# Four graph layers on one core: weight products of the middle layers moved ahead of their tables and into the gathering

## What was changed

- Before stage 2: the columns of W1 are centred (the column's mean over the features is taken off), so that the row's mean drops out of the product. PE turns and multiplies the raw tiles of `X` while DVE still adds the partial sums. When 1/std is known, DVE and ACT scale half of the products each by 1/std times `dis`; that is table g0.
- A "duo" is two tiles. In stages 2 and 3 the next layer's turns and products are put behind the batches 195 to 207: `closed_duos(q)` lists the duos that must be complete after batch q whatever the graph is, one after batch 195 and two after each later one. Copies and scalings go to DVE.
- ACT applies gelu and the scale by `dis` as it evicts a bank. The bias enters with the own row, as bias times the root of `deg`, on DVE in the first 13 batches (`own_rows`).
- `gcn(2)` is gone: the product by W3 is in table g2; `X` enters stage 4 with the own row, and the row statistics are taken in batches 196 to 207.
- The normalising of `X` and the addition of b3 are done in batches 20 to 69 of stage 2.
- Tables are stored four tiles to a DMA, 13 DMAs.

```diff
+        def safe_duos(q):
+
+            tiles = min(T, max(0, (q + 1) * BATCH - B + 1))
+            return tiles // 2 if tiles < T else ND
+
+        def closed_duos(q):
+            return range(safe_duos(q - 1), safe_duos(q))
...
+            def store_tiles(name, buf, g):
+                t0, t1 = 4 * g, min(T, 4 * g + 4)
+                sp.dma_start(table[name][t0 * P:t1 * P, :].rearrange("(t p) d -> p t d", p=P),
+                             buf[:, t0 * D:t1 * D].rearrange("p (t d) -> p t d", d=D)).then_inc(sm("tables_written"), 16)
...
+            for l, name in enumerate(("g1", "g2")):
+                relay(2 + l)
+                for g in range(GS):
+                    sp.wait_ge(sm("gcn_rows"), l * ND + min(ND, 2 * g + 2))
+                    store_tiles(name, H, g)
...
+                for t in duo(i):
+                    last = turn(bank[4 + i % 2][:, t % 2 * D:(t % 2 + 1) * D], tile(X, t))
...
+            def gcn_turn(l, d):
+                pe.wait_ge(*evicted(2 + l, min(T, 2 * d + 2)))
+                if d >= 2:
+                    pe.wait_ge(sm("gcn_aT"), l * ND + d - 1)
+                for t in duo(d):
+                    last = turn(bank[4 + d % 2][:, t % 2 * D:(t % 2 + 1) * D], tile(H, t))
+                last.then_inc(sm("gcn_turned"), 1)
...
+            def next_table(l):
+                def after(q):
+                    for d in closed_duos(q):
+                        gcn_turn(l, d)
+                    for d in closed_duos(q - 1):
+                        gcn_product(l, d)
+                return after
...
-            gcn(0)
-            arm(3)
-            sum_pairs(3)
-            gcn(1)
-            arm(4)
+            for l in range(2):
+                sum_pairs(2 + l, after=next_table(l))
+                for d in closed_duos(QB - 1):
+                    gcn_product(l, d)
+                arm(3 + l)
...
             sum_pairs(4, last_weights)
-            gcn(2)
...
-                    last = sc.copy(tile(into, t), from_[:, 0:D])
+                    if n in (2, 3):
+                        last = sc.activation(tile(into, t), from_[:, 0:D], ACT.Gelu_apprx_tanh, scale=dis[:, t:t + 1])
...
+                    stt(tile(H, t), row_, deg[:, t:t + 1], tile(H, t), ALU.mult, ALU.add).then_inc(sm("own_rows"), 1)
...
+            def next_table(l, q):
+                for d in closed_duos(q - 1):
+                    gcn_copy(l, d)
+                for d in closed_duos(q - 2):
+                    gcn_rows(l, d)
...
+                    own_rows(2 + l, q)
+                    one_hots(2 + l, q)
+                    if l == 0 and 20 <= q < 20 + T:
+                        normal(q - 20, tile(X, q - 20)).then_inc(sm("ln1_rows"), 1)
...
+                next_table(l, QB)
+                next_table(l, QB + 1)
...
             for q in range(QB):
                 last_layer_constants(q)
+                own_rows(4, q)
                 one_hots(4, q)
...
+                closed_stats(q - 1)
+            link(closed_stats(QB - 1))
             layer_norm(7 + NZ)
```

More of the change, by code:

```diff
@@ L597, in arm, with sum_pairs @@
                 pe.sem_inc(sm(f"summed{n}"), 1)
[L599 removed]
+            def sum_pairs(n, between=None, after=None):
                 which, name = AGGS[n]
@@ L777, in _ @@
             pe.wait_ge(sm("rows_out"), GB + 2)
-            arm(2)
[L779 to L794, removed]
-                        if t >= 4:
-                            pe.wait_ge(sm("gcn_taken"), base + t - 3)
-                        to_nodes(bank[t % 4], wt["abc"[l]], aT[t % 4]).then_inc(sm("gcn_product"), 1)
-                pe.wait_ge(sm("gcn_taken"), base + T)
@@ new lines, in _, with own_row, seed @@
+            root(std[:, :], rstd[:, :], 4 + NZ)
+            act.wait_ge(sm("v_scale"), 1)
+            act.wait_ge(sm("v_rows"), ND)
+            for d in range(1, ND, 2):
+                for t in duo(d):
+                    last = sc.activation(tile(H, t), tile(H, t), ACT.Copy, scale=ln_w[:, 0, t:t + 1])
+                last.then_inc(sm("g0_odd"), 1)
+            def own_row(n):
+                def seed(t, to):
+                    act.wait_ge(sm("own_rows"), (n - 2) * T + t + 1)
+                    return sc.copy(to, tile(H, t))
+                return seed
@@ L1380, in _ @@
                     copy(cT[:, s:s + BATCH, :].rearrange("p s j -> p (s j)"), bank[2 + k % 2]).then_inc(sm("cT"), 1)
+            dve.wait_ge(sm("w1_sums"), 1)
+            for h in range(DH):
+                last = stt(wt["a"][:, h, :], bank[6][:, 0:D], -1.0 / D, wt["a"][:, h, :], ALU.mult, ALU.add)
+            last.then_inc(sm("w1_centred"), 1)
             for g in range(-(-T // GT)):
@@ new lines, in gcn_copy, with gcn_rows @@
+            def gcn_copy(l, d):
+                dve.wait_ge(sm("gcn_turned"), l * ND + d + 1)
+                if d >= 4:
+                    dve.wait_ge(sm("gcn_product"), l * ND + d - 3)
+                n = len(duo(d)) * D
+                copy(turned_g[d % 4][:, 0:n], bank[4 + d % 2][:, 0:n]).then_inc(sm("gcn_aT"), 1)
+            def gcn_rows(l, d):
+                dve.wait_ge(sm("gcn_product"), l * ND + d + 1)
+                for t in duo(d):
+                    last = ts(tile(H, t), bank[6 + d % 2][:, t % 2 * D:(t % 2 + 1) * D], dis[:, t:t + 1], None, ALU.mult)
+                last.then_inc(sm("gcn_rows"), 1)
```

197 lines of the change are left out of this document (106 added, 91 removed).

## The program it belongs to

```python
x = _layernorm(x + _L1_gnn_ref(...), axis=-1)          # norm before the third block
def _gcn_layer(x, src, dst, norm, W, b, n_nodes):
    h = x @ W
    msg = h[src] * norm[:, None]                       # norm = dis[src] * dis[dst], dis = deg ** -0.5
    out = jax.ops.segment_sum(msg, dst, num_segments=n_nodes)
    return out + b
x3 = _gcn_layer(x, ..., W1, b1); x3 = gelu(x3)
x3 = _gcn_layer(x3, ..., W2, b2); x3 = gelu(x3)
x3 = _gcn_layer(x3, ..., W3, b3)
x = _layernorm(x + x3, axis=-1)                        # norm after it
```

## The kernel as it stood

| | us |
|---|---|
| median of 3 runs (7357.12 to 7368.0) | 7361.63 |
| the profiled execution's own time | 7364.85 |
| its span | 7362.8 |
| POOL busy | 5124.1 (70%) |
| PE busy | 4579.7 (62%) |
| DVE busy | 2664.6 (36%) |
| ACT busy | 867.3 (12%) |

### Its profile

One profiled execution on the slowest core, in us unless ns is written; L12 is line 12 of the kernel. 1 busy time (PEld: TensorE's weight loads), 2 busy tenths in 40 slices (PEclk: granted clock), 3 DMA queues, 4 the chain that ended last, 5 costly groups with the idle time before them and its releaser, 6 DMA issues.

```text
span 7362.8 us, 61922 instructions
## 1 busy us (share of the span) xinstructions
PE 4579.7 (62%) x16498; PEld 3365.5 (46%) x16498; DVE 2664.6 (36%) x5948; ACT 867.3 (12%) x2041; POOL 5124.1 (70%) x4804
## 2 busy tenths in 40 slices
PE   4666559866666662455557555556555565665657
PEld 2455449645544542343445434435444444444446
DVE  6543112755555555221112111113111125444445
ACT  0000003322222221000002000002000000000002
POOL 5777760288888884677774777774777765777774
PEclk9888879988888886777788777778777786666678
DMA  2334343266666666333333333333333335666661
GB/s 78 103 116 117 105 125 110 29 72 72 71 72 71 72 71 154 117 105 104 105 104 104 104 105 105 105 105 110 105 105 105 104 89 166 194 193 195 192 195 53
DMA packets 497696, 810.88 MB, mean 110 GB/s; under 512 B 97411, under 2 KB 367637, under 8 KB 497365
## 3 DMA queue, kind: packets, MB, share of 16 engines
q0 software_dynamic: 300288, 615.29, 37.3%
q1 hardware_dynamic: 197076, 191.58, 8.1%
HBM read 652.63 MB, written 153.86 MB: 110 GB/s over the span
## 4 chain that ended last, share of the span: by engine, by line
POOL 62%; issue 23%; PE 9%; DVE 4%; DMA 2%; SPq 0%; ACT 0%; DVEq 0%; POOLq 0%; ACTq 0%
POOL ring L472 49%; POOL sums_by_src L494 12%; PE acc L538 3%; PE acc L533 2%; DMA ring<-table_x,idx_dst 1%; PE acc L614 1%; DVE X L1160 1%; DVE H L1018 1%; PE high L533 1%; PE high L538 1%; PE high L524 1%; DMA sums_by_src<-ring,E 1%; DVE ring L1139 0%; PE acc L524 0%; PE high L575 0%
## 5 line engine op out<-in xcount | busy, mean ns | idle before, releaser
L614 PE MATMUL acc<-ring,onehot 128*128 x8320 | 2925.4, 513 | 2160.0 <-DVE onehot L1129 2143.1
L614 PEld LDWEIGHTS acc<-ring,onehot 128*128 128x128 f32 x8320 | 2026.6, 255 | 3028.6 <-issue 2665.1
L472 POOL DMA_INDIRECT ring<-table_g,idx_dst x2346 | 2236.6, 953 | 946.1 <-issue 714.1
L1129 DVE TENSOR_TENSOR onehot<-iota_row,dl_dst 128x512 f32<-128x512 f32 x1040 | 719.1, 692 | 3113.8 <-SPq L262 2972.8
L494 POOL DMA_INDIRECT sums_by_src<-ring,E x782 | 1208.2, 1545 | 582.9 <-ACT high L931 344.0
L472 POOL DMA_INDIRECT ring<-table_x,idx_dst x782 | 821.2, 1050 | 327.9 <-issue 319.7
L472 POOL DMA_INDIRECT ring<-in_x_dram,idx_dst x782 | 782.3, 1000 | 284.4 <-issue 253.5
L774 PE MATMUL high<-H,ring 128*128 x1664 | 545.8, 485 | 455.7 <-ACT high L931 445.6
L774 PEld LDWEIGHTS high<-H,ring 128*128 128x128 f32 x1664 | 375.8, 237 | 550.8 <-issue 490.5
L876 ACT COPY H<-acc 128x256 f32<-128x256 f32 x196 | 73.0, 373 | 3913.9 <-PE acc L614 3913.9
L1371 DVE TENSOR_SCALAR ring<-acc,E 128x128 f32<-128x128 f32 x832 | 283.7, 402 | 575.5 <-PE acc L542 575.5
(11 more groups left out here) (259 smaller groups left out, 2877.6 us busy)
## 6 DMA issues: line engine op xcount, KB each, us to landing
E<-in_edge_attr_dram SPq DMA_DIRECT2D x781, 128.0 KB, 3.2
ring<-table_g,idx_dst POOLq DMA_INDIRECT x2346, 2.8
table_g<-H SPq DMA_DIRECT2D x147, 128.0 KB, 1.7
ring<-sums_by_src SPq DMA_DIRECT2D x36, 512.0 KB, 4.6
sums_by_src<-ring SPq DMA_DIRECT2D x2, 6272.0 KB, 38.3
ring<-in_x_dram,idx_dst POOLq DMA_INDIRECT x782, 2.8
sums_by_src<-ring,E POOLq DMA_INDIRECT x782, 3.8
ring<-table_x,idx_dst POOLq DMA_INDIRECT x782, 3.5
```

Source lines behind the costliest of these rows:

```text
L472: pool.indirect_dma_start(out=ring_v[:, b % SLOTS, 0:D], out_offset=None, in_=table[name][:, :], in_offset=bass.IndirectOffsetOnAxis(ap=id ...
L614: pe.matmul(acc4[:, ds(to, width)], onehot[:, (q * BATCH + j) % ONEHOTS, :], ring[:, ds(slot, width)], start=False, stop=True, skip_group_ ...
L1129: last = tt(onehot[:, s:s + BATCH, :], iota_row[:, :].unsqueeze(1).to_broadcast((P, BATCH, P)), dl_ap[which][:, q * BATCH:(q + 1) * BATCH] ...
```

## Measured

The edit saved 1.5% of the run time.

| | before | after |
|---|---|---|
| median of 4 runs (us) | 7363.27 (7357.12 to 7368.0) | 7253.9 (7249.92 to 7256.02) |
| span of the profiled execution (us) | 7362.8 | 7247.8 |
| POOL busy (us) | 5124.1 | 5124.6 |
| PE busy (us) | 4579.7 | 4554.3 |

The ratio is 0.9852, with a 95% interval of 0.9841 to 0.9864: 109 us faster by the medians, 115 by the two profiled spans. The forecast was 7263, 9 us above what was measured.

A forecast was written before the change was run, and what follows sets the result against it. POOL's 782 gathers were taken to bound each middle stage, leaving only the pauses between stages to shorten. Savings of 40 + 58.4 + 7 - 6 = 99.4 us from 7364.85, then 3.2 for the median, gave 7263 us; range 7238 to 7302.

The forecast's parts named there:

- low bounds: The worst values of the terms for all places changed, said to add to 57 us saved.
- Part 1: After stages 2 and 3: products among the last twelve batches bring the next gather 20 us earlier each, 40 in all.
- the 2.51 us of a batch: Last twelve batches of stages 2 and 3: PE's batch spacing, word load included; with four tiles 6.85 us.
- hand-offs of the tail: End of stages 2 and 3: 3 us added for the last turn awaiting its eviction and each duo's turn a copy.
- Part 2: After stage 4: dropping `gcn(2)` starts the norm 54.4 us earlier, and larger stores save 4 us, between 0 and 7.
- Rival C: Table stores before stages 2 and 5: no faster in fours, losing 11 us, giving 7274; chance 0.08.
- Part 3: Between stages 1 and 2: PE's products beside DVE's sums and faster stores save 7 us, between 3 and 12.
- Part 4: Within the gathering stages: vector work moved beside gathers stretches them, 6 us lost, between nothing and 16.
- Rival B: Gathers beside vector work: POOL is locked for whole operations, 16 us lost instead of 6, giving 7273; chance 0.10.
- Rival D: Three stages of gathers: all stretch as in stage 5, 0.096 us more each, 225 us, giving 7482; chance 0.02.
- Rival A: Last twelve batches: hand-offs between PE and DVE do not overlap, 3 us more each, giving 7335; chance 0.08.
- Rival E: Last twelve batches: PE stays at half clock, 83 us more after each stage, giving 7429; chance 0.02.

The follow-up runs named there:

- e1: The changed kernel with all turns and products of stages 2 and 3 put back behind the last batch; 7307.61 us.
- e3: The changed kernel with every table stored in 49 one-tile pieces of 128 KB, as in the kernel before; 7256.28 us.
- e6: The changed kernel with unused 128x1024 vector operations behind the one-hots of batches 30 to 189, one input in stage 3, two in stage 4; 7412.52 us.
- e10: The changed kernel with shorter unused vector operations in batches 30 to 189: one-input 128x256 in stage 3, two-input 128x512 in stage 4; 7303.06 us.
- e4: The changed kernel with turns and products spread over all of stages 2 and 3, by a list right for this graph alone; median 7226.76 us.
- e7: The changed kernel with the first eight store groups of the two middle tables issued from ACT's queue instead of SP's; median 7252.02 us.
- e8: The changed kernel with only the two middle tables stored in one-tile pieces of 128 KB; median 7249.6 us.
- e5: As e4, with each group of four tiles of the two middle tables also stored during the stage once its rows are there; 7203.35 us.
- e2: The changed kernel with no store of the two middle tables before all their rows are there; 7286.77 us.

## Looking back

### Why the prediction was right, and where its terms were off

The direction, the places and the size were right; the sum was 99.4 where the two profiled spans differ by 115.0. The sum of the low bounds is 14 + 54.4 + 3 - 16 = 55, not 57, which moves nothing here. By its steps:

**Part 1, 20 us after each of stages 2 and 3: 27.5 and 25.2.** The mechanism held: PE sets the last twelve batches, and e1, which takes the overlap away, gives the gain back. The term that was mis-sized is the 2.51 us of a batch. That number came from batches with nothing queued behind them, where PE is idle for half a microsecond before each and then takes 1.99 for it. With turns and products queued, the 1.92 us load runs beside them, and a batch adds 1.73: 1.73 + 0.87 + 3.46 = 6.06. Twelve times 0.78 is 9.4 us too many. The hand-offs of the tail were also dearer in the forecast, by 2: from the last product's end at 3978.0 to the gather are 3.8 us, not 5.7. Against these stand the stop ahead of batch 205 and the batch behind it, 3.7 us together after stage 2 and 5.2 after stage 3, where the forecast had nothing. It had said of SP's backlog that it drains under PE's work; it does, but it stretches PE's word load. That 20 came nearer than the batch's error of 9.4 alone would have let it is luck: the stop stood against it. Turns and products of the other tiles cost what the earlier trace rows gave, 0.22 and 0.86 a tile.

**Part 2, 58.4 us: 58.5.** The match to 0.1 is closer than the terms deserve, since pauses of kernels that are alike in this place differ by 1.1. The norm starts 0.5 us behind the eviction where 0.8 was assumed, 54.7 less than before, and from the first normalised tile to the gather it is 23.6 where 23.2 was worked out. e3 confirms the term of the stores: with single ones the pause is 5 us longer. Rival C, stores no faster in fours, is out.

**Part 3, 7 us, between 3 and 12: 5.2 in this profile.** The other runs with the same code in this place gave 99.2 to 103.1 us, so the gain is 1.7 to 5.6, and the forecast's 7 lies outside. The forecast had the scalings start at 2938; they start at 2940.7. DVE's groups end at 2935.0, 1.5 later than before: 0.4 by their start and 1.0 by one wait for the partial sums to be read in. PE was to be done with the others by then; its last three tiles' products start at 2936.6 and end at 2939.3. What is left without the larger stores is e3's 104.9, the 104.8 of before. Moving the product ahead of the norm gave nothing that a run here shows; that piece was not tried alone.

**Part 4, 6 us lost: nothing that shows.** POOL's gathers take 745 us as before. The forecast priced by the length of the operation. What counts is how far an operation within SBUF reaches beyond the first 0.13 us of the next gather (e6, e10); the 98 scalings and the copies of the last batches read PSUM, and held none of the gathers that they reached into. A normalisation in stage 2 follows the one-hot, and lies in POOL's pause. Timeline of the changed kernel:

```profile
3141.27 0.41 DVE L1220 TENSOR_SCALAR X<-X,mean,rstd 128x256 f32<-128x256 f32 x1
...
3141.59 0.95 POOL L499 DMA_INDIRECT ring<-table_g,idx_dst  x1 [0.30 <-issue]
3141.59 0.46 DVE L1504 TENSOR_TENSOR X<-X,bias 128x256 f32<-128x256 f32 x1
```

It ends at 3141.68, 0.09 us into the gather. That is no luck of one batch: the landing of a gather releases the one-hot, so that DVE's work keeps nearly the same place against the gathers. Of the 49 normalisations 48 reach into a gather, half of them by 0.14 us or less, and these 48 gathers are 1.7 us longer in sum. The place itself, though, the forecast had not looked at: a longer operation there, as e6 shows, would have cost 0.24 us and more each. Rival B, the whole-operation lock, gave 16 us for this and was wrong in the sum, though the lock is real. Rival D, stretched gathers in every stage, needed 0.045 us more a gather to decide, and the middle stages' gathers have none of it.

**Rival A**, hand-offs in every batch: batches of 6.06 exclude it. **Rival E**, half clock: the granted clock was 0.69 over ten us from 3895, and 1.00 from 3905 on.

In the sum the errors did not cancel: part 1 was 12.6 us too small and the gathers' loss 6 too large, against 1.8 that part 3 lacked, and the range held them.

### What to carry to other kernels

A duration taken from instructions with nothing queued around them contains the wait for their address loads (here 2.51 us for what adds 1.73 in a dense stretch); before it goes into a sum for a dense stretch, look for the same instruction in a dense stretch. When vector work runs beside gathers, ask of an operation within SBUF not how long it is but how far it reaches past the next gather's start, and of any operation first whether it reads PSUM. And when products are moved under a stage, their stores become the next limit: here 13 us of each pause that e4 left were stores, and they went when they were issued one by one during the stage.

### What was not expected of the hardware

- PE's load of eight numbers from SBUF takes 1.92 us and is hidden behind queued matmuls; DVE's of two takes 0.50 and ACT's of one 0.28. While several 512 KB stores run, with the DMA queue at 103% between 3953 and 3958, PE's took 7.09 us; in e4, at 103% too, 7.55; in e7 one took 5.67 beside ACT's stores, with 128 KB stores in e8 3.49, beside single 512 KB stores in e5 at most 3.1, and with no stores in e2 1.93. DVE's own load went from 0.5 to 1.85. That full queues are the cause, rather than something else in those stores, is argued from these; it was not measured by itself.
- A gather is held by a vector operation within SBUF that was running before it, with one input or two, until that operation ends, and then needs 0.82 us; one that starts first is hardly touched (0.95, and 1.08 where the operation began 0.17 to 0.18 us after it). Operations that read PSUM hold no gather (77 gathers of 0.94 to 0.96).
- The pauses of kernels that are alike in a place differ by up to 4 us from run to run (36.4, 37.8, 38.2 and 40.7 after stage 2), so that a gain of 4 us or less in a pause is not shown by the pause of one profile. Here it was worth asking where the 4 us lie: in two batches, and outside these the same pauses agree within 0.8.
